# An audio-tower layer on 8 cores: second group's inputs loaded ahead of weights, TensorE fed a tile of ones while it waits, and rounding left to an int16 write

## The chip, the cores and the metric

One Trainium2 chip, all 8 cores, each with an eighth of the batch and the same program. The metric is the device time in microseconds (us) of the slowest core; lower is better.

## The reference

Input `x` is (64, 96, 512), float32. Three stages with residuals:

```python
# 1 token attention, per batch element: q, k, v are 32 channels x 512 positions each
weight = softmax(einsum('bct,bcs->bts', q * scale, k * scale), axis=-1)
h = einsum('bts,bcs->bct', weight, v)                        # (64, 32, 512)
# 2 grouped-query attention, 16 query and 4 key/value heads of 128, RMS norm and rotary on q and k, causal over 32 rows
h = h + attn(layernorm(h), Wq, Wk, Wv, qn_w, kn_w) @ Wo.T
# 3 feed-forward with ternary weights
def quantize(w):
    gamma = mean(abs(w)); return clip(round(w / (gamma + 1e-8)), -1, 1)
x1, x2 = z @ quantize(w1).T, z @ quantize(w2).T              # z = layernorm(h), 512 -> 1408
h = h + (sigmoid(x1) * x2) @ quantize(w3).T                  # 1408 -> 512
```

## The kernel before

A core has 8 batch elements, in 2 groups of 4. Products that need float32 accuracy are split: an operand becomes a high part (rounded by a cast) and a low part (operand minus high part), and TensorE (PE) multiplies high x high, high x low and low x high.

**Token stage** (span 0 to 57 us). For each element m, `rows(m, half)` (L877) multiplies q by k into four PSUM banks, two per half; VectorE (DVE) takes row maxima (`maxima`, L601), splits them and releases `turn_max(m)` (L891), a transpose on PE; ScalarE (ACT) copies the result into the operand tile (`take_max`, L422) and PE forms the scores again the other way round, maximum already subtracted (`cols(m, i)`, L898, four per m); ACT takes exponentials (`exps`, L426); GpSimd (POOL) sums them (`sum_exps`, L333). The element loop on PE is written out at L1063: `rows` of element m+2 stand between the `cols` of element m, so `rows(4, 0)`, the first of the second group, stands in the pass of m = 2, between `cols(2, 1)` and `cols(2, 2)`.

The operand tiles `QK[g]` hold three copies of 32 channels, one under the other: high q, high q, low q against high k, low k, high k. The first group's is loaded three times from HBM (`qk_thrice`, one DMA per element, semaphores `thrice_loaded`); ACT casts it (L512, L514), and the low parts are formed by DVE (elements 0 and 3: L763, L765, L772) and by POOL (elements 1 and 2: L378, L379). The second group's is loaded once (`qk_raw`, 128 partitions), cast by ACT to `qk_high` (L516), subtracted by POOL in place (`split_low`, L328: q then k), and copied within SBUF by six DMAs of 256 KB from the queue of SP (`stack`, L267). `rows(4, 0)` waits for all six (L882).

SP's queue at the start: `qk_thrice` of element 0, the identity, `qk_thrice` of 1 to 3, `qk_raw`, weight chunk 0 (1 MB), the six copies of `stack`, v of both groups, small tables, weight chunks 1 and 2. ACT's order: casts of elements 0 to 3, cast of `qk_raw`, `take_max(0)`, then per m four `exps`, a quarter of the cast of weight chunk 0 (m = 0 to 3) or chunk 1 (m = 4 to 7) (L430), and `take_max(m + 1)`. DVE, after the first element's maxima, waits until ACT has cast all four elements, forms element 3's low parts (L770 to L772), then takes the maxima of element 1.

**Projections** (57 to 100 us). `project(n, c)` (L943) multiplies group n's normalised rows by weight chunk c, 12 matmuls. It needs both parts of chunk c (`w_split[c]`). The high part is ACT's cast (`w_high`, L437; 128x2048), the low part is DVE's `w_low` (L667) or, for chunks 2, 6 and 8, POOL's (L347). DVE's order at the boundary is: low part of chunk 0 (L773), `finish_tokens(0)` (L612), `normalise(0)`, `apply_norm(0)` (L781), low part of chunk 1 (L782), `x_low(0)` (L783), `finish_tokens(1)`, `normalise(1)`, low part of chunk 3. ACT's there is: `w_high(2)`, `x_high(0)`, `w_high(3)`.

**Feed-forward** (to the end). For each of the three matrices, in four chunks of 128x1408: ACT sums the absolute values (L463), PE totals them, DVE inverts; ACT multiplies by the inverse and adds 1.5 * 2^23, which rounds (`round_`, L466, 12 instructions); DVE subtracts that constant and takes the minimum with 1 (L687), then the maximum with -1 (L690), into the float16 tile `ternary`. `up(0)` (L1017) waits for the first 8 chunks.

Of the kernel before, what the change touches and what calls it, by code (L numbers as in the profile page):

```python
# [21 lines left out]
F16 = mybir.dt.float16  # L22
ALU = mybir.AluOpType
# [4 lines left out]
P = 128  # L28
# [33 lines left out]
MAGIC = 1.5 * 2.0 ** 23  # L62
# [36 lines left out]
def program(nc, thrice_in, qk_in, vt_in, w_in, w_ffn_in, rotary_in, norm_in, mask_in, ident_in, out):  # L99
    with ExitStack() as ctx:  # L100
# [95 lines left out]
        def read_by_dve(e):  # L196
# [24 lines left out]
        abs_summed, inv_set, rounded, topped, tern_done = (sem("abs_summed"), sem("inv_set"), sem("rounded"),  # L221
                                                           sem("topped"), sem("tern_done"))
# [39 lines left out]

        block = ctx.enter_context(nc.Block())

        @block.sync
        def _(sp):
            def stack():  # L267

                def put(third, of, src):
                    rows = slice(third * CH, (third + 1) * CH)  # L270
                    sp.dma_start(QK[1][rows, of, :, :].bitcast(FP32), src[:, of, :]).then_inc(stacked, DMA)

                sp.wait_ge(qk_high, 1)
                put(0, 0, high)
                put(1, 0, high)
                put(0, 1, high)
                put(2, 1, high)
                sp.wait_ge(q_low, 1)
                put(2, 0, raw)
                sp.wait_ge(k_low, 1)  # L280
                put(1, 1, raw)
# [11 lines left out]
            for b in range(GB):  # L293
                sp.dma_start(thrice[:, b, :, :], thrice_in[:, b]).then_inc(thrice_loaded[b], DMA)
                if b == 0:
                    sp.dma_start(ident[:, :], ident_in).then_inc(ident_loaded, DMA)
            sp.dma_start(raw[:, :, :], qk_in).then_inc(qk_loaded, DMA)
            load_w(0)
            stack()
# [27 lines left out]
        def _(pool):  # L327
# [46 lines left out]
            for g in range(NG):  # L374
                nc.gpsimd.memset(QK[g][PARTS:CONTRACT, 1, :, :].bitcast(FP32), 1.0).then_inc(const_set, 1)
            for b in (1, 2):
# [6 lines left out]
            split_low()  # L383
# [29 lines left out]
        def _(act):  # L413
# [52 lines left out]
            def round_(w, c):  # L466

                act.wait_ge(inv_set, w + 1)
                nc.scalar.activation(raw_ffn[w][:, chunk(c)], raw_ffn[w][:, chunk(c)], ACT.Copy, bias=MAGIC,  # L469
                                     scale=inv_gamma[:, w:w + 1]).then_inc(rounded, 1)  # L470

# [37 lines left out]
            for b in range(GB):  # L509
                act.wait_ge(thrice_loaded[b], DMA)  # L510
                if b == 0:
                    nc.scalar.copy(QK[0][0:PARTS, 0, b, :], thrice[:, b, 0, :]).then_inc(qk_rounded, 1)  # L512
                else:
                    nc.scalar.copy(QK[0][0:PARTS, :, b, :], thrice[:, b, :, :]).then_inc(qk_rounded, 1)  # L514
            act.wait_ge(qk_loaded, DMA)
# [667 lines left out]
```

## Time and profile before

| | us |
|---|---|
| median of 3 runs | 179.68 |
| the runs | 179.47, 179.68, 187.96 |
| the profiled execution: its own time | 179.72 |
| its span (first to last instruction, slowest core) | 177.9 |
| spans of the eight cores | 175.3 to 177.9 |

The span leaves out what lies around the first and last instruction (1.8 us here). All rows below are of core 4, the slowest, unless they say otherwise. PE is TensorE's matmul side, PEld its weight loads, SPq the DMA-issuing queue of SP. A row of the timeline has start, duration, engine, line, operation, tile written <- tiles read, shape, count, and in brackets how long the engine was idle before and what released it.

### The profile page before, as it was taken

The page shows a single profiled execution, that of the slowest core. Times are in us where ns is not written, and L with a number is a line of the kernel's source. Part 1 is how long each engine was busy: PE and PEld are TensorE (multiplying, and loading weights), DVE is VectorE, ACT ScalarE, POOL GpSimd, SP SyncE. Part 2 cuts the span into 40 slices and gives each one's busy share as a digit, 9 for nine tenths or more (in the row PEclk, how much of TensorE's full clock was granted, in tenths as well). Part 3 has the DMA queues.
Part 4 walks back from the last instruction along what each step waited for, and adds up shares of the span by engine and source line. Part 5 has one row for each costly group of instructions (what it writes and reads, how often), then busy time and mean ns, then how long its engine had stood idle before and what let it go on. Part 6 is the DMA issues. An engine that isn't in the chain of part 4 may idle for free.

```text
span 177.9 us, 2491 instructions; the slowest of 8 cores (175.3 to 177.9 us)
## 1 busy us (share of the span) xinstructions
PE 152.4 (86%) x898; PEld 106.0 (60%) x898; DVE 121.8 (68%) x200; ACT 111.6 (63%) x216; POOL 83.7 (47%) x55
## 2 busy tenths in 40 slices
PE   0463975999989999999999559999999998999992
PEld 0231532643322588788688358788877887889540
DVE  0649682676768989955599994798499646674511
ACT  2346591795668446996895484989289828537200
POOL 8278684885486986987589299000100010000000
PEclk9999997599999999999999965579978999999999
DMA  5997999920033399586677992040405500000011
GB/s 148 192 305 165 129 126 302 324 98 4 2 99 136 103 339 259 186 256 217 239 236 234 279 307 70 0 162 0 162 6 181 143 0 4 0 0 4 0 59 59
DMA packets 5788, 24.62 MB, mean 138 GB/s; under 512 B 784, under 2 KB 912, under 8 KB 4496
## 3 DMA queue, kind: packets, MB, share of 16 engines
q1 hardware_dynamic: 5776, 24.46, 48.7%
q8 instruction: 7, 0.11, 0.3%
q14 instruction: 5, 0.04, 0.1%
HBM read 22.36 MB, written 0.52 MB: 129 GB/s over the span
## 4 chain that ended last, share of the span: by engine, by line
PE 53%; issue 13%; DMA 12%; DVE 10%; ACT 6%; SPq 3%; POOL 2%; POOLq 0%; DVEq 0%
DMA qk_parts<-qk_raw 6%; DMA qk_thrice<-in_qk_thrice 5%; PE proj L1037 5%; PE proj L952 4%; PE proj L1038 4%; PE proj L954 4%; PE proj L953 4%; PE act_ring L903 4%; PE proj L983 3%; DVE scores_sb L701 3%; PE tok_den L996 3%; PE proj L887 3%; PE act_ring L1052 3%; PE act_ring L1051 3%; PE tok_den L997 3%
## 5 line engine op out<-in xcount | busy, mean ns | idle before, releaser
L605 DVE TENSOR_REDUCE tok_den<-proj 128x1 f32<-128x512 f32 x32 | 20.5, 692 | 11.6 <-PE proj L887 11.5
L428 ACT ACTIVATE exps<-act_ring 128x512 f32<-128x512 f32 x32 | 18.4, 596 | 13.9 <-PE act_ring L903 13.5
L887 PE MATMUL proj<-qk_parts 96*128 96x512 f32 x32 | 14.5, 550 | 12.6 <-DVE qk_parts L765 6.6
L345 POOL TENSOR_TENSOR rstd<-var,minus_half 128x1 f32<-128x1 f32 x4 | 4.6, 1160 | 35.2 <-DVE var L627 35.2
L1037 PE MATMUL proj<-x_hi,ternary 128*128 128x128 f16 (+1 forms) x120 | 19.8, 244 | 0.6 <-DVE x_lo L733 0.5
L952 PE MATMUL proj<-w_hi,x_hi 128*128 128x512 f32 x48 | 19.8, 412 | 0.4 <-issue 0.3
L1038 PE MATMUL proj<-x_lo,ternary 128*128 128x128 f16 (+1 forms) x120 | 19.7, 244 | 0.0
L954 PE MATMUL proj<-w_hi,x_lo 128*128 128x512 f32 x48 | 19.0, 396 | 0.0
L953 PE MATMUL proj<-w_lo,x_hi 128*128 128x512 f32 x48 | 18.9, 395 | 0.0
L903 PE MATMUL act_ring<-qk_parts 98*128 98x512 f32 x32 | 16.1, 537 | 2.7 <-ACT qk_parts L424 2.1
L341 POOL TENSOR_TENSOR exp_sums<-exp_sums,exps 128x512 f32<-128x512 f32 x12 | 15.3, 1276 | 6.1 <-ACT exps L428 5.4
L670 DVE TENSOR_TENSOR w_lo<-w_raw,w_hi 128x2048 fp32r<-128x2048 f32 x7 | 17.0, 2429 | 1.3 <-ACT w_hi L442 1.3
L469 ACT ACTIVATE ffn_raw<-ffn_raw,inv_gamma 128x1408 f32<-128x1408 f32 x12 | 17.1, 1462 | 0.0
L463 ACT ACTIVATE ternary<-ffn_raw 128x1408 f16<-128x1408 f32 x12 | 16.6, 1388 | 0.6 <-DMA ffn_raw<-in_w_ffn 0.6
L887 PEld LDWEIGHTS proj<-qk_parts 96*128 96x128 f32 x32 | 7.9, 264 | 15.2 <-issue 8.8
L350 POOL TENSOR_TENSOR w_lo<-w_raw,w_hi 128x2048 fp32r<-128x2048 f32 x3 | 15.9, 5306 | 0.7 <-ACT w_hi L442 0.7
L455 ACT ACTIVATE squares<-proj 128x128 f32<-128x128 f32 x40 | 10.7, 301 | 8.1 <-PE proj L954 8.1
L903 PEld LDWEIGHTS act_ring<-qk_parts 98*128 98x128 f32 x32 | 6.9, 224 | 14.7 <-ACT exps L428 9.1
L442 ACT CAST w_hi<-w_raw 128x2048 fp32r<-128x2048 f32 x8 | 15.4, 1922 | 0.0
L359 POOL TENSOR_TENSOR roped<-rope_cos,rope_sin 128x512 f32<-128x512 f32 x8 | 12.4, 1548 | 5.5 <-DVE rope_sin L655 5.5
L341 POOL TENSOR_TENSOR exp_sums<-exps 128x512 f32<-128x512 f32 x8 | 11.3, 1418 | 4.7 <-ACT exps L428 4.7
L983 PE MATMUL proj<-probs_t,v 32*128 32x128 f32 x64 | 9.6, 360 | 4.2 <-DVE probs_t L713 4.2
(134 smaller groups left out, 347.8 us busy)
## 6 DMA issues: line engine op xcount, KB each, us to landing
w_raw<-in_w_attn SPq DMA_DIRECT2D x10, 1024.0 KB, 5.8
ffn_raw<-in_w_ffn SPq DMA_DIRECT2D x12, 704.0 KB, 8.8
qk_thrice<-in_qk_thrice SPq DMA_DIRECT2D x4, 384.0 KB, 6.7
qk_parts<-qk_high SPq DMA_DIRECT2D x4, 256.0 KB, 6.3
qk_raw<-in_qk SPq DMA_DIRECT2D x1, 512.0 KB, 10.3
qk_parts<-qk_raw SPq DMA_DIRECT2D x2, 256.0 KB, 10.4
v_t<-in_v_t SPq DMA_DIRECT2D x2, 256.0 KB, 11.4
out<-ffn_raw SPq DMA_DIRECT2D x2, 256.0 KB, 2.0
```

The lines of the kernel that those rows point to most:

```text
L341: nc.gpsimd.tensor_tensor(SUM[m][:, :], before[:, :], exp_tile(m, i)[:, :], ALU.add).then_inc(summed, 1)
L428: nc.scalar.activation(exp_tile(m, i)[:, :], bank[:, :], ACT.Exp, scale=TOK_SCALE).then_inc(ring_read, 1)
L469: nc.scalar.activation(raw_ffn[w][:, chunk(c)], raw_ffn[w][:, chunk(c)], ACT.Copy, bias=MAGIC, scale=inv_gamma[:, w:w + 1]).then_inc(round ...
L605: ins = nc.vector.reduce_max(row_max[:, m, 2 * half + i:2 * half + i + 1], PB[2 * half + i][:, :], AX.X)
L670: nc.vector.tensor_tensor(w_lo[s][:, :], w_raw[s][:, :], w_hi[s][:, :].bitcast(FP32), ALU.subtract).then_inc(w_split[j], 1)
L887: ins = nc.tensor.matmul(PB[t][:, :], QK[g][0:PARTS, 0, b, t * P:(t + 1) * P], QK[g][0:PARTS, 1, b, :], start=True, stop=True)
L903: nc.tensor.matmul(bank[:, :], QK[g][:, 1, b, i * P:(i + 1) * P], QK[g][:, 0, b, :], start=True, stop=True).then_inc(ring_full, 1)
L952: nc.tensor.matmul(bank[:, :], xh[n][:, k, :], high, start=(k == 0), stop=False)
L953: nc.tensor.matmul(bank[:, :], xh[n][:, k, :], low, start=False, stop=False)
L954: ins = nc.tensor.matmul(bank[:, :], xl[n][:, k, :], high, start=False, stop=(k == KD - 1))
L1037: nc.tensor.matmul(dst, w, x2h[:, k, n0 * P:n1 * P], start=(k == 0), stop=False)
L1038: ins = nc.tensor.matmul(dst, w, x2l[:, k, n0 * P:n1 * P], start=False, stop=(k == KD - 1))
```

## The change

1. **Loads.** `qk_raw` is issued right behind element 0's `qk_thrice`. The six copies stand ahead of weight chunk 0. Two of them are issued by ACT right after its cast of `qk_raw`, which now stands behind the cast of element 0; a third (low q) is issued by ACT after the cast of element 3. SP keeps three. POOL splits `qk_raw` before it forms the low parts of elements 1 and 2.
2. **Casts.** ACT casts no quarter of a weight chunk in m = 0 to 3; the four quarters of m = 4 to 7 are chunk 0's; chunk 1 is cast whole after the last exponential, ahead of chunk 2. On DVE the low part of chunk 0 moves to where chunk 1's stood, and chunk 1's behind `finish_tokens(1)`.
3. **Ones.** PE multiplies the 128x128 tile of ones (float32) by itself: 14 times before the first `rows`, 6 times before `turn_max(0)`, which now stands ahead of `rows(1, 0)`, and once in each pass m = 0 to 3. The results are not used. The wait for the identity moves behind `rows(0, 1)`.
4. **Rounding.** ACT's 12 `round_` are gone. DVE's first instruction multiplies by the inverse, takes the minimum with 1 and writes int16; its second takes the maximum with -1 and writes float16 over it.

```diff
@@ SP
+        def put(engine, third, of, src):
+            rows = slice(third * CH, (third + 1) * CH)
+            engine.dma_start(QK[1][rows, of, :, :].bitcast(FP32), src[:, of, :]).then_inc(stacked, DMA)
                 sp.wait_ge(qk_high, 1)
-                put(0, 0, high)
-                put(1, 0, high)
-                put(0, 1, high)
-                put(2, 1, high)
-                sp.wait_ge(q_low, 1)
-                put(2, 0, raw)
+                put(sp, 1, 0, high)
+                put(sp, 2, 1, high)
                 sp.wait_ge(k_low, 1)
-                put(1, 1, raw)
+                put(sp, 1, 1, raw)
...
                 if b == 0:
+                    sp.dma_start(raw[:, :, :], qk_in).then_inc(qk_loaded, DMA)
                     sp.dma_start(ident[:, :], ident_in).then_inc(ident_loaded, DMA)
-            sp.dma_start(raw[:, :, :], qk_in).then_inc(qk_loaded, DMA)
+            stack()
             load_w(0)
-            stack()
@@ POOL
+            pool.wait_ge(const_set, NG)
+            split_low()
+            pool.wait_ge(k_low, 1)
             for b in (1, 2):
...
-            split_low()
             pool.wait_ge(ones_set, 2)
@@ ACT
                     nc.scalar.copy(QK[0][0:PARTS, 0, b, :], thrice[:, b, 0, :]).then_inc(qk_rounded, 1)
+                    act.wait_ge(qk_loaded, DMA)
+                    nc.scalar.copy(high[:, :, :].bitcast(F32R), raw[:, :, :]).then_inc(qk_high, 1)
+                    act.wait_ge(qk_high, 1)
+                    put(act, 0, 0, high)
+                    put(act, 0, 1, high)
                 else:
                     nc.scalar.copy(QK[0][0:PARTS, :, b, :], thrice[:, b, :, :]).then_inc(qk_rounded, 1)
-            act.wait_ge(qk_loaded, DMA)
-            nc.scalar.copy(high[:, :, :].bitcast(F32R), raw[:, :, :]).then_inc(qk_high, 1)
+            act.wait_ge(q_low, 1)
+            put(act, 2, 0, raw)
             take_max(0)
...
-                        w_high_quarter(m // KD, m % KD)
+                        if m >= GB:
+                            w_high_quarter(0, m - GB)
...
+            w_high(1)
             w_high(2)
             x_high(0)
@@ DVE
-                nc.vector.tensor_scalar(tern[:, w, chunk(c)], raw_ffn[w][:, chunk(c)], -MAGIC, 1.0, ALU.add, ALU.min
+                whole = tern[:, w, chunk(c)].bitcast(I16)
+                nc.vector.tensor_scalar(whole, raw_ffn[w][:, chunk(c)], inv_gamma[:, w:w + 1], 1.0, ALU.mult, ALU.min
                                         ).then_inc(topped, 1)
                 dve.wait_ge(topped, n)
-                nc.vector.tensor_scalar(tern[:, w, chunk(c)], tern[:, w, chunk(c)], -1.0, None, ALU.max
-                                        ).then_inc(tern_done, 1)
+                nc.vector.tensor_scalar(tern[:, w, chunk(c)], whole, -1.0, None, ALU.max).then_inc(tern_done, 1)
...
-            w_low(0)
             finish_tokens(0)
...
             apply_norm(0, h1[0][:, :], xn[:, :], xn_done)
-            w_low(1)
+            w_low(0)
             x_low(0)
             finish_tokens(1)
+            w_low(1)
             normalise(1, h1[1][:, :], 1.0)
             w_low(3)
@@ PE
-            pe.wait_ge(ident_loaded, DMA)
+            def keep_busy(count):
+                for _ in range(count):
+                    nc.tensor.matmul(OUT[:, 0:P], ones[:, :], ones[:, :], start=True, stop=True)
+
             pe.wait_ge(ones_set, 2)
+            keep_busy(14)
             pe.wait_ge(const_set, NG)
             rows(0, 0)
             rows(0, 1)
+            pe.wait_ge(ident_loaded, DMA)
+            keep_busy(6)
+            turn_max(0)
             rows(1, 0)
-            turn_max(0)
             rows(1, 1)
             for m in range(M):
+                if m < GB:
+                    keep_busy(1)
```

## Rows read from the trace of the kernel before

**Rows 1.** The page: PE's busy share in tenths, 40 slices of 4.45 us.
```profile
PE   0463975999989999999999559999999998999992
```

**Rows 2.** The chain that ended last: start, us, what.
```profile
60.97 0.24 PE proj L953
...
114.04 0.43 PE tok_den L997
```

**Rows 3.** Timeline, core 4, 0 to 36 us.
```profile
6.63 2.04 PE L887 MATMUL proj<-qk_parts 96*128 96x512 f32 x4 [6.63 <-DVE qk_parts L765]
6.74 1.04 ACT L514 CAST qk_parts<-qk_thrice 96x1024 fp32r<-96x1024 f32 x1 [1.48 <-DMA qk_thrice<-in_qk_thrice]
...
13.36 1.04 ACT L516 CAST qk_high<-qk_raw 128x1024 fp32r<-128x1024 f32 x1
13.43 2.96 DVE L772 TENSOR_TENSOR qk_parts<-qk_thrice,qk_parts 32x512 fp32r<-32x512 f32 x2 [2.68 <-ACT qk_parts L514]
14.43 0.57 ACT L424 CAST qk_parts<-act_ring 2x512 fp32r<-2x512 f32 x1
14.43 2.57 SPq L271 DMA_DIRECT2D qk_parts<-qk_high  x4
...
20.51 0.57 ACT L424 CAST qk_parts<-act_ring 2x512 fp32r<-2x512 f32 x1
...
28.81 1.22 PE L887 MATMUL proj<-qk_parts 96*128 96x512 f32 x2 [2.67 <-DMA qk_parts<-qk_raw]
```

**Rows 4.** Stretches: us; PE, PEld, DVE, ACT, POOL busy; granted PE clock; DMA share; GB/s.
```profile
10.00:15.00 5.00, 2.93 (x8) 1.55 (x8) 2.22 (x5) 3.67 (x4) 3.39 (x4) 1.00 0.82 283
...
18.00:28.00 10.00, 7.64 (x24) 3.83 (x23) 6.77 (x16) 6.79 (x12) 7.75 (x7) 1.00 1.09 128
```

**Rows 5.** Timeline, core 4, 36 to 64 us.
```profile
36.10 0.57 ACT L424 CAST qk_parts<-act_ring 2x512 fp32r<-2x512 f32 x1
...
55.33 1.89 ACT L442 CAST w_hi<-w_raw 128x2048 fp32r<-128x2048 f32 x1
...
56.82 2.28 DVE L670 TENSOR_TENSOR w_lo<-w_raw,w_hi 128x2048 fp32r<-128x2048 f32 x1
...
57.54 1.07 PE L927 MATMUL proj<-exp_sums,ones 128*32 128x512 f32 x8
...
59.62 0.70 DVE L616 STREAM_TRANSPOSE den_t<-proj 128x512 f32<-128x512 f32 x1
...
59.80 0.47 PE L952 MATMUL proj<-w_hi,x_hi 128*128 128x512 f32 x1 [0.34 <-issue]
```

**Rows 6.** Timeline of DVE, then of POOL, 60 to 110 us.
```profile
62.12 0.69 DVE L625 BATCH_NORM_STATS2 stats<-h 128x6 f32<-128x512 f32 x1
...
93.88 5.00 DVE L701 TENSOR_TENSOR scores_sb<-scores_sb,rms_inv 128x512 f32<-128x512 f32 x1
...
93.25 5.08 POOL L350 TENSOR_TENSOR w_lo<-w_raw,w_hi 128x2048 fp32r<-128x2048 f32 x1
...
106.23 4.56 POOL L350 TENSOR_TENSOR w_lo<-w_raw,w_hi 128x2048 fp32r<-128x2048 f32 x1
```

**Rows 7.** Stretches, columns as in rows 4.
```profile
29.00:30.00 1.00, 1.00 (x3) 0.76 (x4) 0.00 (x0) 0.00 (x0) 0.00 (x0) 0.50 1.05 387
...
132.00:134.00 2.00, 2.00 (x6) 1.62 (x5) 1.97 (x4) 2.00 (x3) 0.00 (x0) 0.50 0.01 4
```

**Rows 8.** Groups by line: busy, mean ns | idle before.
```profile
L605 DVE TENSOR_REDUCE tok_den<-proj 128x1 f32<-128x512 f32 x32 | 20.5, 692 | 11.6 <-PE proj L887 11.5
L687 DVE TENSOR_SCALAR ternary<-ffn_raw 128x1408 f16<-128x1408 f32 x12 | 10.6, 884 | 1.6 <-ACT ffn_raw L469 1.6
L690 DVE TENSOR_SCALAR ternary<-ternary 128x1408 f16<-128x1408 f16 x12 | 6.3, 527 | 0.4
```

**Rows 9.** Timeline of DVE, 132 to 144 us: first of six clip pairs, and what follows them.
```profile
132.44 0.89 DVE L687 TENSOR_SCALAR ternary<-ffn_raw 128x1408 f16<-128x1408 f32 x1
...
143.80 0.69 DVE L727 TENSOR_TENSOR h<-tok_out,h 128x512 f32<-128x512 f32 x1 [3.09 <-PE tok_out L1001]
```

More of the change, by code:

```diff
@@ L22 @@
 F16 = mybir.dt.float16
+I16 = mybir.dt.int16
 ALU = mybir.AluOpType
@@ L61 @@
 NBANKS = 4
-MAGIC = 1.5 * 2.0 ** 23
 GATES = ((0, 4, 0, 1), (4, 5, 0, 2), (5, 7, 0, 2), (7, 9, 0, 2), (9, 11, 0, 2), (0, 4, 1, 2))
@@ L220, in program @@
         x2n_done, x2h_done = sem("x2n_done"), sem("x2h_done")
-        abs_summed, inv_set, rounded, topped, tern_done = (sem("abs_summed"), sem("inv_set"), sem("rounded"),
-                                                           sem("topped"), sem("tern_done"))
+        abs_summed, inv_set, topped, tern_done = sem("abs_summed"), sem("inv_set"), sem("topped"), sem("tern_done")
         gate_full, tanhed, gated, hid_hi, hid_lo = sem("gate_full"), sem("tanhed"), sem("gated"), sem("hid_hi"), sem("hid_lo")
@@ L267, in stack @@
             def stack():
-                def put(third, of, src):
-                    rows = slice(third * CH, (third + 1) * CH)
-                    sp.dma_start(QK[1][rows, of, :, :].bitcast(FP32), src[:, of, :]).then_inc(stacked, DMA)
                 sp.wait_ge(qk_high, 1)
-                put(0, 0, high)
-                put(1, 0, high)
-                put(0, 1, high)
-                put(2, 1, high)
-                sp.wait_ge(q_low, 1)
-                put(2, 0, raw)
+                put(sp, 1, 0, high)
+                put(sp, 2, 1, high)
                 sp.wait_ge(k_low, 1)
-                put(1, 1, raw)
+                put(sp, 1, 1, raw)
             def load_w(j):
@@ L464, in abs_sum @@
                                      ).then_inc(abs_summed, 1)
[L466 to L470, printed above, removed]
             def take_turned(n, c):
@@ L557, in _ @@
             take_turned(1, 3)
-            round_(0, 0)
             w_high(8)
@@ L565, in _ @@
             w_high(9)
-            round_(0, 1)
-            round_(0, 2)
-            round_(0, 3)
             abs_sum(1, 0)
@@ L576, in _ @@
             for c in range(FFN_CHUNKS):
-                round_(1, c)
-            for c in range(FFN_CHUNKS):
                 abs_sum(2, c)
@@ L581, in _ @@
             x2_high(1)
-            round_(2, 0)
             hidden_high(0)
-            round_(2, 1)
             for s in range(1, len(GATES)):
@@ L587, in _ @@
                 hidden_high(s)
-                if s in (1, 4):
-                    round_(2, 2 + s // 4)
         @block.vector
@@ L685, in clip @@
                 n = FFN_CHUNKS * w + c + 1
-                dve.wait_ge(rounded, n)
-                nc.vector.tensor_scalar(tern[:, w, chunk(c)], raw_ffn[w][:, chunk(c)], -MAGIC, 1.0, ALU.add, ALU.min
+                dve.wait_ge(inv_set, w + 1)
+                whole = tern[:, w, chunk(c)].bitcast(I16)
+                nc.vector.tensor_scalar(whole, raw_ffn[w][:, chunk(c)], inv_gamma[:, w:w + 1], 1.0, ALU.mult, ALU.min
                                         ).then_inc(topped, 1)
                 dve.wait_ge(topped, n)
-                nc.vector.tensor_scalar(tern[:, w, chunk(c)], tern[:, w, chunk(c)], -1.0, None, ALU.max
-                                        ).then_inc(tern_done, 1)
+                nc.vector.tensor_scalar(tern[:, w, chunk(c)], whole, -1.0, None, ALU.max).then_inc(tern_done, 1)
             def take_scores(n):
```

## The prediction

> **What bounds the kernel now.** I read the page first. PE is busy 90% or more from 53 to 98 us and again from 107 us to the end, so delays made there go to the end, and work taken from another engine there is worth nothing by itself [rows 1]. The loose part is the start. I read it in the timeline. ACT releases the element loop with `take_max(0)` at 14.43 us, straight behind the casts of element 3's input and of `qk_raw`, whose DMAs land last. DVE cannot take element 1's maxima until element 3's low parts are formed (13.43 + 2.96 us), so `take_max(1)` comes at 20.51. In the pass of m = 2 PE stands 2.67 us, until 28.81, for the six copies in SBUF [rows 3]. Then it runs at half clock (granted 0.50: the 1.2 GHz level) for a while [rows 7]. `take_max(4)` comes at 36.10 [rows 5].
>
> The second place is the boundary to the projections. After its last exponential ACT casts chunk 2 (55.33), DVE forms chunk 1's low part (56.82 to 59.10), and `project(0, 0)` starts at 59.80 [rows 5]. From there PE is full.
>
> **Loads (part 1).** The amount to land before the element loop can run is the same: four times 393 KB, 64 KB, and 524 KB of `qk_raw`, 2.16 MB. Its last piece was cast at 13.36 [rows 3]. What changes is which piece is last: now element 3's. `qk_raw` should land between 6.74, when the second batch of 393 + 64 KB did, and some 3 us later; I take 8.0. ACT casts it (1.04), SP and ACT issue four copies (2.57 for four by one queue, 0.64 each). POOL then splits it, and only after that forms the low parts of elements 1 and 2.
>
> Element 3's input lands at 13.4 if the copies take nothing from it. Copies in SBUF ran at 128 GB/s with the DMAs full [rows 4]; ACT's first two are 524 KB, 4.1 us of all DMA time, and they now run from another queue beside the loads still open. So 13.4 to 17.5, and I take 15.2, since about half of the loads' bytes should be through when the copies begin. Then on ACT: cast 1.04, issue of the third copy 0.64, `take_max(0)` at 16.9 instead of 14.43, 2.5 us later. DVE: element 3's low parts start at 16.3; the 2.96 us held some waiting for POOL, of which less is left, so I take 1.9, to 18.2 instead of 16.39. Everything to `take_max(1)` moves by that: 20.51 + 1.8 = 22.3.
>
> From there I gain. `take_max(1)` to `take_max(4)` took 36.10 - 20.51 = 15.6 us for three passes, with the wait and the slow clock in it. A pass without either has DVE's four maxima as its bound, 4 x 0.69 [rows 8] and the small splits, about 3.1 us, since ACT no longer has a quarter of a cast in it; I take 3.3. Three make 9.9, `take_max(4)` at 32.2: 3.9 us earlier. Is the wait for the copies gone? Before, chunk 0's 1.05 MB went ahead of them, 3.7 us at 283 GB/s [rows 4]. Without it they are there at 28.8 - 3.7 = 25.1 us, and PE now asks for them half a pass after `take_max(2)`, at 22.3 + 3.3 + 1.8 = 27.4. It is hidden by 2.3 us. What would be late next is chunk 0 for its quarter in m = 4: 25.1 + 3.7 = 28.8, needed past 34. The whole part is worth -5.7 us if element 3 lands at 13.4 and -1.6 at 17.5; value -3.9.
>
> The Trainium skill (DMA: Bandwidth & Descriptors, Issuing engines are not separate DMA queues) says that DMAs started by different engines run on the same 16 DMA engines and interleave, and that a second issuer only saves the issue time. By it ACT's copies delay element 3 for as long as both are open, and the value is nearer to -1.6 than to -5.7. No row here shows two queues at once.
>
> **Ones (part 3).** The rows have no 128-column float32 product. The nearest is the float32 one of 512 columns, four side by side in 1.07 us [rows 5], so at most 0.27 us for 128 columns at the fast level and twice that at the slow one; and at least a fourth of it. Fourteen end at 1.1 + 7.5 = 8.6 us at the latest, well under it if they run fast; `rows(0, 0)` started at 6.63 [rows 3]. Up to 2 us late on PE, but what it feeds (element 0's maxima) is not needed before 16.9, so it costs nothing; the cover is the late `take_max(0)`, and without it it would cost these 2 us. What they bring is a fast clock for the first four `rows`, for the same reason worth nothing: PE then waits for POOL (a quarter of the 5.08 us of its 2048-column subtraction [rows 6] is 1.3 for each 512 columns: the split from 9.1 to 11.7, element 1's low parts to 14.3), and from 15.5 to 16.9 again for ACT, and I expect it to be back at the slow level when the loop begins. The four single products add at most 0.5 us each to a pass that PE does not bound at the fast level. Sum 0, ends -1.0 (the clock holds through the first pass) and +1.0.
>
> **Casts (part 2).** At the boundary, in the old times: ACT casts chunk 1 from 55.33 and then chunk 2, 1.89 each [rows 5], to 59.1, and `x_high(0)` ends at 59.7. DVE forms chunk 0's low part where chunk 1's was, to 59.10, `x_low(0)` to 60.4, so `project(0, 0)` starts 0.65 later. Then `finish_tokens(1)`, 59.62 to 62.12 before [rows 5, 6], 2.5 us, now to 62.9, and only then chunk 1's low part. POOL meanwhile starts chunk 2's at 59.1, and that takes 4.56 undisturbed. DVE's subtraction of two tiles in SBUF does not run beside POOL's: `scores_sb` took 5.00 us from 93.88 where POOL's subtraction ran from 93.25 for 5.08 [rows 6]. So DVE begins at 63.7 and ends 2.2 later, at 65.9. PE has done `project(0, 0)` (12 x 0.235 from 60.45) at 63.3 and stands 2.6 us. Before, `project(0, 1)` began at 62.6. Cost +3.3 us, on the full path. With POOL out of the way it would be +2.5; nothing on ACT or PE hides it, as all of `project(0, c)` are behind it in PE's order.
>
> **The clock at that wait.** After its idle of 2.67 us PE worked at 0.50 [rows 3, 7]. The new one is as long. Half clock costs 0.43 against 0.24 us a matmul [rows 2]; a dense stretch at 0.50 as that from 131 to 134.5 [rows 7] has 8 such, 8 x 0.19 = 1.5 us, and a second such stretch would double it. Ends 0 and +3.0; I take +1.6.
>
> **Rounding (part 4).** ACT loses 12 instructions, all beside a full PE [rows 1]: 0. DVE's first instruction (0.884) gets a pointer operand and int16 output, its second (0.527) int16 input [rows 8]; no row has int16. Packed as before, the pair stays near 1.4 to 1.6 us. At one element at a time (a 512-column DVE pass is 0.69, 2048 columns 2.28, so 1408 columns are 1.62 [rows 5, 6]) a pair takes 3.24. Six pairs begin at 132.44 and DVE is next needed at 143.80 [rows 9], so a pair may take 1.89 before anything is late. Value 0, other end 6 x (3.24 - 1.89) = +8.1.
>
> The Trainium skill (VectorE: DVE Perf Modes, What auto-detection actually checks) says that the mode follows from the width of the tensors and their place, not from the kind of number. By it the sum stays 0; the unpacked pair is then excluded. No row here shows it.
>
> **Sum.** -3.9 + 0 + 3.3 + 1.6 + 0 = +1.0 us on a profiled execution of 179.72, whose own time is at the median of 179.68: 180.7 us. A measurement of this kernel tells about 2%, 3.6 us, from no change. The forecast is no change.
>
> **Rivals.**
> - *The clock holds at the new wait.* Matmuls before and after it are dense. -3.9 + 3.3 = -0.6: 179.1 us. Against it: the earlier idle, as long, was followed by 0.50. Chance 0.2, still within.
> - *The start gains fully.* Element 3's input lands at 13.4, the ones keep PE at the fast level through the first passes, and the low part of chunk 1 slips in ahead of POOL's: -5.7 - 1.0 + 2.5 = -4.2: 175.5 us. For it: the DMAs are not full in 10 to 15 us (share 0.82). Chance 0.13, faster.
> - *Copies ahead of element 3 (the other side).* The two queues share by turns, the copies being slow in every DMA engine, and element 3 lands at 17.5 or later: `take_max(0)` at 19.2, -1.6. With two slow-clock stretches: -1.6 + 3.3 + 3.0 = +4.7: 184.4 us. It decides from a landing at 16.5 us. Chance 0.15.
> - *The int16 write loses the packed modes*: +8.1 + 1.0: 188.8 us. Chance 0.05, slower.
> - *The ones do nothing.* Float32 products of ones don't raise the clock or it falls before the loop: as forecast, 180.7, and part of it.
>
> **How the numbers follow.** Forecast 0.47, its neighbour 0.2, full start 0.13, copies ahead 0.15, int16 0.05. Faster by over 2%: 0.13 and a little of the neighbour, 0.16. Slower: 0.15 and 0.05, 0.20. Within: 0.64. Range 176.5 to 184.4: from the terms' inner ends (-5.0 + 3.3 - 1.0 = -2.7, and half of the full-start case) to the copies-ahead case; outside are the int16 case and half of the full start.
>
> **What would show it.** Right: `take_max(0)` at 16 to 18 us, no idle of PE before the first `rows` of element 4, `take_max(4)` near 32, PE idle 2 to 3 us ahead of `project(0, 1)` on DVE's low part of chunk 1, granted clock 0.50 behind it, DVE's clip pair near 1.5 us. Wrong: `take_max(0)` at 14 or at 19, no idle at `project(0, 1)`, a clip pair over 1.9 us, or a gain in the feed-forward stage.

## The result and the profile after

The changed kernel takes 182.27 us (median of 10 runs) against 179.68 for the kernel before beside it: ratio 1.0143, 95% interval 1.0104 to 1.0182. The interval excludes 1, so it is slower, by 1.4%, which is within the 2%. The forecast was 180.7. Some executions of every kernel here run several per cent longer than the rest (187.96 us in the table of the kernel before); every ratio is of the others alone, and casts_only had too few of those for one. The profiled execution took 183.67 us, 1.4 above the median of its kernel, so from here on times inside the kernel are given as means over the eight cores, each from the start of the core's span, and single rows serve to show the mechanism.

On the page of the changed kernel, PE's busy share and its granted clock, 40 slices of 4.5 us each:
```profile
PE   7494698999988669999999919999999998999992
PEclk9967569999999987999999985569987999999999
```
Against [rows 1] PE is busy from the first slice (the ones), the hole in slices 6 and 7 is nearly gone, and there is a new one at 59 to 68 us (slices 14 and 15), with the clock lowered in slices 15 and 16. It is lowered from 9 to 27 us too (slices 3 to 6).

The timeline of core 3, the slowest, at the start (start, duration, engine, line, operation, output and input, and in brackets the idle time before and what ended it), for comparison with [rows 3, 5]:
```profile
8.76 2.05 PE L878 MATMUL proj<-qk_parts 96*128 96x512 f32 x4 [2.30 <-DVE qk_parts L756]
...
14.22 0.58 SPq L283 DMA_DIRECT2D w_raw<-in_w_attn  x1
...
15.02 1.25 POOL L378 TENSOR_TENSOR qk_parts<-qk_thrice,qk_parts 32x512 fp32r<-32x512 f32 x1
...
16.32 2.08 PE L878 MATMUL proj<-qk_parts 96*128 96x512 f32 x4 [2.79 <-POOL qk_parts L378]
...
16.46 0.56 ACTq L265 DMA_DIRECT2D qk_parts<-qk_raw  x1
...
17.53 2.35 DVE L763 TENSOR_TENSOR qk_parts<-qk_thrice,qk_parts 32x512 fp32r<-32x512 f32 x2 [4.66 <-ACT qk_parts L512]
19.81 2.47 DVE L595 TENSOR_REDUCE tok_den<-proj 128x1 f32<-128x512 f32 x4
...
21.24 1.19 PE L878 MATMUL proj<-qk_parts 96*128 96x512 f32 x2 [1.56 <-DVE tok_den L595]
...
30.32 0.73 PE L878 MATMUL proj<-qk_parts 96*128 96x512 f32 x2 [0.70 <-DMA qk_parts<-qk_raw]
...
35.36 0.57 ACT L422 CAST qk_parts<-act_ring 2x512 fp32r<-2x512 f32 x1
```
DVE reaches element 1's maxima (L595) only behind element 3's low parts (L763), and these only behind ACT's late cast of element 3. The `rows` of element 2 (21.24) wait for DVE's maxima of element 1; those of element 4 (30.32) wait 0.70 us for the copies in SBUF. The last of the six copies was issued by ACT at 16.46, behind SP's load of weight chunk 0 (14.22), and landed at 30.28. `take_max(4)` is the last row.

The pass from `take_max(1)` to `take_max(2)` on that core, as one stretch (columns as in [rows 4]):
```profile
23.79:27.88 4.09, 4.00 (x15) 2.55 (x15) 2.68 (x7) 2.85 (x6) 3.02 (x3) 0.76 0.99 241
```
PE is busy nearly all of it, at a granted clock of 0.76.

The same core at the boundary to the projections, for comparison with [rows 5, 6]:
```profile
54.62 3.69 ACT L440 CAST w_hi<-w_raw 128x2048 fp32r<-128x2048 f32 x2
...
58.39 4.58 POOL L346 TENSOR_TENSOR w_lo<-w_raw,w_hi 128x2048 fp32r<-128x2048 f32 x1 [2.48 <-ACT w_hi L440]
...
59.62 0.47 PE L943 MATMUL proj<-w_hi,x_hi 128*128 128x512 f32 x1 [0.86 <-DVE x_lo L631]
...
61.94 3.19 DVE L660 TENSOR_TENSOR w_lo<-w_raw,w_hi 128x2048 fp32r<-128x2048 f32 x1
...
65.18 0.50 PE L943 MATMUL proj<-w_hi,x_hi 128*128 128x512 f32 x1 [2.52 <-DVE w_lo L660]
```
Chunk 1's low part on DVE (L660) is handed out at 61.94 while POOL's subtraction runs to 62.97, and ends at 65.13. PE stands 2.52 us for it; on the other cores it is 2.52 to 2.55. In stretches of that core (columns as in [rows 4]) the granted clock falls behind the wait, as behind the old one [rows 7]:
```profile
65.20:68.00 2.80, 2.80 (x10) 2.25 (x11) 2.73 (x4) 0.00 (x0) 1.79 (x1) 0.77 1.02 274
68.00:70.00 2.00, 2.00 (x6) 1.57 (x5) 1.48 (x4) 0.56 (x5) 0.75 (x1) 0.50 0.95 318
```
On core 2, with the same wait, it stays:
```profile
65.20:68.00 2.80, 2.80 (x14) 2.27 (x13) 2.28 (x7) 1.15 (x8) 0.84 (x1) 1.00 1.02 306
68.00:70.00 2.00, 2.00 (x12) 1.64 (x11) 1.75 (x5) 1.64 (x10) 1.97 (x2) 1.00 0.18 65
```

The table cuts each profiled execution at the same events on each core and gives the mean of eight: `take_max(0)`; from it to `take_max(1)`; three passes to `take_max(4)`; three more to `take_max(7)`; from there to the first product of `project(0, 0)`; from that to `x_high(1)`, which comes behind all of `project(0, c)`; and the rest of the span. The other kernels are described under the experiments.

| kernel | take 0 | to 1 | 1 to 4 | 4 to 7 | 7 to project | project to x_high(1) | rest | span |
|---|---|---|---|---|---|---|---|---|
| before | 14.15 | 5.67 | 15.68 | 13.68 | 10.17 | 9.67 | 107.61 | 176.62 |
| changed | 16.06 | 6.49 | 11.23 | 13.56 | 10.70 | 13.79 | 107.27 | 179.09 |
| casts_again | 13.86 | 5.67 | 15.34 | 13.63 | 10.70 | 13.44 | 107.74 | 180.39 |
| no_ones | 15.79 | 6.66 | 10.82 | 13.55 | 10.70 | 13.39 | 107.37 | 178.30 |
| wait_ones | 16.37 | 6.43 | 10.93 | 13.56 | 10.70 | 12.48 | 107.46 | 177.93 |
| sp_copies | 15.51 | 6.85 | 11.04 | 13.56 | 10.70 | 13.58 | 107.09 | 178.34 |
| dve_back | 15.32 | 6.71 | 10.85 | 13.56 | 20.50 | 11.54 | 108.08 | 186.57 |
| order_back | 15.89 | 6.28 | 10.93 | 13.56 | 10.17 | 9.66 | 107.38 | 173.88 |
| order_back_again | 16.33 | 6.27 | 10.89 | 13.56 | 10.17 | 9.66 | 107.64 | 174.52 |
| order_back_no_ones | 15.58 | 6.67 | 10.75 | 13.55 | 10.17 | 9.66 | 107.72 | 174.09 |
| start_order | 13.47 | 9.31 | 10.84 | 13.56 | 10.16 | 9.66 | 107.63 | 174.64 |

First two lines: the start gains 1.9 + 0.8 - 4.45 = -1.7 us by `take_max(4)`, and the boundary loses 0.5 + 4.1. The two other columns shrink by 0.1 and 0.3; the latter, "rest", runs from 106.7 to 108.1 over the eight cores of the changed kernel alone. Together that is +2.5, beside +2.6 between the medians.

DVE's two groups of the clip, for comparison with [rows 8] (busy us, mean ns of one, idle before):
```profile
L679 DVE TENSOR_SCALAR ternary<-ffn_raw,inv_gamma 128x1408 int16<-128x1408 f32 x12 | 11.3, 944 | 0.0
L682 DVE TENSOR_SCALAR ternary<-ternary 128x1408 f16<-128x1408 int16 x12 | 6.3, 527 | 0.4
```
A pair is 1.47 us.

### The profile page after: what moved, and what is told of

Read it like the earlier page. It is cut to its first block, busy times and chain, and to the rows that moved or that the text cites. A ratio compares the mean times of both kernels' runs of the same rounds, so it can differ in the third digit from the quotient of the medians.

```text
span 181.8 us, 2574 instructions; the slowest of 8 cores (176.9 to 181.8 us)
## 1 busy us (share of the span) xinstructions
PE 159.1 (88%) x946; PEld 114.5 (63%) x946; DVE 122.0 (67%) x200; ACT 95.1 (52%) x201; POOL 78.7 (43%) x55
## 4 chain that ended last, share of the span: by engine, by line
PE 49%; DMA 15%; DVE 14%; issue 12%; ACT 6%; SPq 1%; POOLq 0%; POOL 0%; DVEq 0%
DMA qk_parts<-qk_raw 8%; DMA qk_thrice<-in_qk_thrice 7%; PE proj L1028 4%; PE proj L1029 4%; PE proj L943 4%; PE proj L944 4%; PE proj L945 4%; PE proj L974 3%; PE act_ring L894 3%; ACT w_hi L440 3%; DVE scores_sb L692 3%; PE tok_den L987 3%; PE act_ring L1043 3%; PE act_ring L1042 3%; PE tok_den L988 2%
## 5 line engine op out<-in xcount | busy, mean ns | idle before, releaser
L595 DVE TENSOR_REDUCE tok_den<-proj 128x1 f32<-128x512 f32 x32 | 20.5, 691 | 7.6 <-PE proj L878 7.6
L943 PE MATMUL proj<-w_hi,x_hi 128*128 128x512 f32 x48 | 20.6, 428 | 3.4 <-DVE w_lo L660 2.5
L944 PE MATMUL proj<-w_lo,x_hi 128*128 128x512 f32 x48 | 19.7, 409 | 0.0
L878 PE MATMUL proj<-qk_parts 96*128 96x512 f32 x32 | 12.8, 501 | 7.4 <-POOL qk_parts L378 2.8
L660 DVE TENSOR_TENSOR w_lo<-w_raw,w_hi 128x2048 fp32r<-128x2048 f32 x7 | 17.3, 2467 | 1.3 <-ACT w_hi L440 1.3
L440 ACT CAST w_hi<-w_raw 128x2048 fp32r<-128x2048 f32 x9 | 17.2, 1923 | 0.0
L894 PE MATMUL act_ring<-qk_parts 98*128 98x512 f32 x32 | 15.2, 511 | 0.8 <-ACT exps L426 0.7
L346 POOL TENSOR_TENSOR w_lo<-w_raw,w_hi 128x2048 fp32r<-128x2048 f32 x3 | 14.2, 4740 | 2.5 <-ACT w_hi L440 2.5
L355 POOL TENSOR_TENSOR roped<-rope_cos,rope_sin 128x512 f32<-128x512 f32 x8 | 10.3, 1294 | 9.1 <-DVE rope_sin L645 9.1
L943 PEld LDWEIGHTS proj<-w_hi,x_hi 128*128 128x128 f32 x48 | 9.4, 195 | 6.9 <-DVE w_lo L660 3.0
L878 PEld LDWEIGHTS proj<-qk_parts 96*128 96x128 f32 x32 | 7.2, 239 | 9.8 <-issue 4.7
L1028 PEld LDWEIGHTS proj<-x_hi,ternary 128*128 128x128 f16 x120 | 11.7, 98 | 1.7 <-DVE x_lo L724 0.7
```

Of the source, the lines that this page charges most:

```text
L440: nc.scalar.copy(w_hi[s][:, :], w_raw[s][:, :]).then_inc(w_high_done, 1)
L595: ins = nc.vector.reduce_max(row_max[:, m, 2 * half + i:2 * half + i + 1], PB[2 * half + i][:, :], AX.X)
L660: nc.vector.tensor_tensor(w_lo[s][:, :], w_raw[s][:, :], w_hi[s][:, :].bitcast(FP32), ALU.subtract).then_inc(w_split[j], 1)
L878: ins = nc.tensor.matmul(PB[t][:, :], QK[g][0:PARTS, 0, b, t * P:(t + 1) * P], QK[g][0:PARTS, 1, b, :], start=True, stop=True)
L894: nc.tensor.matmul(bank[:, :], QK[g][:, 1, b, i * P:(i + 1) * P], QK[g][:, 0, b, :], start=True, stop=True).then_inc(ring_full, 1)
L943: nc.tensor.matmul(bank[:, :], xh[n][:, k, :], high, start=(k == 0), stop=False)
```

## The experiments

Every kernel below computes all of the reference. In the short diffs lines with + and - are against the kernel named.

**Undoing the casts' order: order_back**, against the changed kernel. The first half stands on ACT, the second on DVE.
```
                         if m >= GB:
-                            w_high_quarter(0, m - GB)
+                            w_high_quarter((m - GB) // 2, 2 * (m % 2))
                         if m + 1 < M:
                             take_max(m + 1)
+                    if i == 3 and m >= GB:
+                        w_high_quarter((m - GB) // 2, 2 * (m % 2) + 1)
-            w_high(1)
...
+            w_low(0)
             finish_tokens(0)
...
-            w_low(0)
+            w_low(1)
             x_low(0)
             finish_tokens(1)
-            w_low(1)
```


> The changed kernel with the casts and low parts in the old place: ACT casts all eight quarters of chunks 0 and 1 inside the loop, two in each of the passes 4 to 7 (one of them behind the last exponential of the pass), and DVE's order is that of the kernel before. The early loads, the ones and the int16 rounding stay. My theory: the wait and its clock go (-4.1), and project(0, 0) starts some 0.6 us earlier than in the changed kernel, so 177.5 us. Rival (ACT bounds the passes 4 to 7, and the second quarter costs 0.6 us in each): 180 us.

Measured: 177.39 us, ratio to the kernel before 0.9872 (0.981 to 0.9935). Core 3 at the boundary:
```profile
54.17 2.28 DVE L661 TENSOR_TENSOR w_lo<-w_raw,w_hi 128x2048 fp32r<-128x2048 f32 x1
...
55.28 5.64 POOL L346 TENSOR_TENSOR w_lo<-w_raw,w_hi 128x2048 fp32r<-128x2048 f32 x1 [1.31 <-ACT w_hi L440]
...
57.16 0.47 PE L944 MATMUL proj<-w_hi,x_hi 128*128 128x512 f32 x1 [0.33 <-issue]
```
DVE comes first now, and it is POOL that takes 5.64 instead of 4.58, which nobody waits for (in the kernel before it took 6.27 in the same place). The passes 4 to 7 are as long with two quarters as with one (13.56), since ACT had idle time behind the last exponential of a pass (0.77 us behind that of m = 4 and 0.78 behind that of m = 5, on core 3 of the changed kernel; a quarter of a cast takes 0.61). The whole boundary is back at 10.17 + 9.66. My theory holds, its rival doesn't.

**DVE's order alone: dve_back**, the second half of that diff.

> The changed kernel with one edit on DVE alone: w_low(0) is formed right after the loop over elements again and w_low(1) ahead of x_low(0), as in the kernel before. My theory (the move of w_low(1) behind finish_tokens(1) costs about 2.5 us of PE idle ahead of project(0, 1), and the clock that falls there about 1.6 us more): both go, PE has no idle over 0.5 us ahead of project(0, 1), and the time is 182.3 - 4.1 = 178.2 us. Rival (the low part was late because ACT casts chunk 1 late, not because of DVE's order): w_low(1) now waits for ACT's cast and holds x_low(0), project(0, 0) starts 2 us later and the time stays at 182.

Measured: 191.15 us, 1.064 (1.0565 to 1.0714). Both theories missed, by 13 and 9 us. Core 1:
```profile
52.80 2.29 DVE L660 TENSOR_TENSOR w_lo<-w_raw,w_hi 128x2048 fp32r<-128x2048 f32 x1 [7.42 <-ACT w_hi L431]
...
55.01 0.71 DVE L606 STREAM_TRANSPOSE den_t<-tok_den 128x512 f32<-128x512 f32 x1
...
60.82 4.73 POOL L346 TENSOR_TENSOR w_lo<-w_raw,w_hi 128x2048 fp32r<-128x2048 f32 x1
61.06 6.63 DVE L660 TENSOR_TENSOR w_lo<-w_raw,w_hi 128x2048 fp32r<-128x2048 f32 x1
61.20 1.12 PE L927 MATMUL proj<-ident,xn 128*128 128x128 f32 x4 [6.28 <-DVE xn L622]
...
67.61 0.68 DVE L631 TENSOR_TENSOR x_lo<-proj,x_hi 128x512 fp32r<-128x512 f32 x1
```
I had looked at the place where chunk 1's low part went and not at the one that chunk 0's came from. Chunk 0's last quarter is now cast in the last pass, so `w_low(0)` ahead of `finish_tokens(0)` holds DVE for 7.42 us, and with it the totals and the norm: the first `den_t` starts 7.13 us behind `take_max(7)` on every core, where the changed kernel has 1.10. That is 6.0 of the 9.8 us by which `project(0, 0)` starts later (column "7 to project", 20.50 beside 10.70). The other 3.8 come from the second moved line: `w_low(1)` now stands ahead of `x_low(0)`, meets POOL's subtraction and takes 6.63 us, and only then (67.61) are the rows' low parts formed that `project(0, 0)` needs. So the rival was right that chunk 1's low part would hold `x_low(0)`, but what it met there was POOL, and neither theory had the wait for chunk 0. The two halves of the change's part 2 belong together: with its casts, DVE's order could not stay. order_back avoids both waits: chunk 0 is cast by the pass of m = 5, and chunk 1 inside the loop, so that its low part starts ahead of POOL's subtraction.

**The casts alone on the kernel before: casts_only**, and once more as casts_again.
```
-                        w_high_quarter(m // KD, m % KD)
+                        if m >= GB:
+                            w_high_quarter(0, m - GB)
...
+            w_high(1)
             w_high(2)
```
and DVE's order as in the changed kernel.

> The kernel before with only the part on the casts: ACT casts one quarter of chunk 0 in each of the passes 4 to 7 and chunk 1 whole behind the loop; DVE forms w_low(0) ahead of x_low(0) and w_low(1) behind finish_tokens(1). My theory: +3.3 for the later project(0, 0) and the wait of project(0, 1) and +1.6 for the clock, 184.6 us; PE idle 2.5 us ahead of project(0, 1). Rival (the passes 0 to 3 gain what the cast of a quarter cost there, 4 x 0.6 us): 182.2 us. Second rival (the loss lies in the start and not here): 180 us.

> The kernel before with only the part on the casts, once more, since the first measurement of it gave no ratio. Expected as before by my theory: 184.6 us; by what its first profile shows (PE idle 2.53 us on all eight cores ahead of project(0, 1), take_max(4) no earlier than in the kernel before): 183.5 to 184.5 us.

casts_only gave no ratio; its profiled execution took 183.53 us, with PE idle 2.53 to 2.55 us ahead of `project(0, 1)`. casts_again gave 183.73 us, 1.0224 (1.0176 to 1.0272), where 184.6 was expected. PE idles 2.53 to 2.56 us ahead of `project(0, 1)` on all cores. By the table the part costs 0.53 + 3.77 at the boundary and gives at most 0.3 back in the passes 1 to 4: the rival by which ACT's quarters cost 0.6 us in each early pass falls for that kernel, in which the wait for the copies still stands in the third pass. Whether they cost something where that wait is gone was not tried: no run has the new loads with the quarters left in the passes 0 to 3.

**Is it POOL or the order on DVE: low_first**, against the changed kernel.
```
             x_low(0)
-            finish_tokens(1)
             w_low(1)
+            finish_tokens(1)
```


> The changed kernel, with DVE's low part of chunk 1 ahead of finish_tokens(1) instead of behind it. My theory (a subtraction of two tiles in SBUF on DVE gets nowhere while POOL's runs, and POOL's on chunk 2 starts 1 us before it): it starts 2.5 us earlier and ends within 0.5 us of where it ended, at POOL's end + 2.2; the record shows over 5 us for it, PE still waits 2.5 us ahead of project(0, 1), and finish_tokens(1) comes 2.5 us later: 182.3 to 184.5 us. Rival (only the order on DVE made it late): it takes 2.3 us, the wait is gone, 178 to 180 us.

Measured: 184.12 us, 1.0238 (1.0182 to 1.0294). The profiled execution took 186.52, 2.4 more, but the intervals used here are the same on all its cores (5.68 to 5.71 us for the low part, its end 2.15 behind POOL's). Core 1:
```profile
58.17 4.59 POOL L346 TENSOR_TENSOR w_lo<-w_raw,w_hi 128x2048 fp32r<-128x2048 f32 x1 [2.49 <-ACT w_hi L440]
...
59.22 5.68 DVE L660 TENSOR_TENSOR w_lo<-w_raw,w_hi 128x2048 fp32r<-128x2048 f32 x1
...
65.68 0.76 PE L943 MATMUL proj<-w_hi,x_hi 128*128 128x512 f32 x1 [3.24 <-DVE den_t L606]
```
Handed out 2.5 us earlier against the start of `project(0, 0)` than in the changed kernel, it still ends 2.14 us behind POOL (62.76 to 64.90; there 62.97 to 65.13; in dve_back 65.55 to 67.69). So within the reach of POOL's subtraction it is that one, not the place in DVE's order, that sets its end. My theory holds in this and in the time. The wait of 2.5 us that it named became 3.24: `project(0, 1)` now also waits for `den_t` (L606), which is queued behind the low part.

**The clock at the wait: wait_ones**, against the changed kernel.
```
+                if (n, c) == (0, 1):
+                    pe.wait_ge(h1_done, 1)
+                    keep_busy(12)
                 if n == 0:
                     pe.wait_ge(w_split[c], 1)
```


> The changed kernel, with twelve more products of ones on TensorE between project(0, 0) and its wait for chunk 1's low part (0.19 us each at the fast level, so 2.3 of the 2.5 us of that wait). My theory (the wait of 2.5 us lets the clock fall, which costs 1.6 us behind it): PE is busy up to project(0, 1), the clock behind it stays at 1.0, 182.3 - 1.6 = 180.7 us; project(0, 1) starts no later. Rival (the clock falls for another reason, or the ones don't hold it): 182.3 us and a granted clock of 0.5 to 0.6 in the window behind the wait.

Measured: 181.81 us, 1.0116 (1.0042 to 1.019), beside 1.0143 for the changed kernel: 0.5 us less, where 1.6 was expected, and the intervals overlap, so the times alone don't decide. The profile does. Stretches of core 3:
```profile
62.00:66.00 4.00, 4.00 (x22) 3.34 (x21) 3.68 (x5) 0.31 (x3) 2.37 (x1) 1.00 1.01 301
66.00:70.00 4.00, 4.00 (x21) 3.29 (x20) 3.47 (x9) 2.34 (x17) 2.01 (x3) 1.00 0.87 255
```
From `project(0, 0)` to `x_high(1)` it takes 12.47 to 12.49 us on all eight cores. In the changed kernel it takes 12.49 on the one core where the clock stayed, and 13.81 to 14.03 on the other seven. The mean span of the eight cores is 1.16 us shorter (177.93 beside 179.09). So the wait itself is worth 12.48 - 9.67 = 2.8 us and the clock behind it 1.55 where it falls, 1.3 in the mean. Where it fell is also shown by casts_again: three cores at 12.47 to 12.49, five at 14.00 to 14.05. In the five profiles with this wait and no ones in it (the changed kernel, casts_only, casts_again, no_ones, sp_copies) the clock fell on 28 of 40 cores; with the ones it fell on none of eight.

**The ones: no_ones**, the changed kernel without `keep_busy`, and **order_back_no_ones**.

> The changed kernel without any product of ones on TensorE; nothing else changes. My theory: the ones bring and cost nothing that reaches the end: 182.3 us within 1, take_max(0) at the same time, the first pass as long. Rival (they keep the clock up in the first passes): the first pass at the slow level is 1 to 2 us longer, 183.5 to 184.5 us. Second rival (their single products and the late first rows cost time): 181 us.

> As order_back, without any product of ones. In the changed kernel their removal changed nothing (182.4 beside 182.3 us). My theory: also nothing here, 177.4 us within 0.7. Rival (they hid behind the loss at the boundary, and pay where that is gone): 178.5 us or more.

Measured: 182.36 us, 1.0137 (1.0063 to 1.021), and 177.58 us, 0.9878 (0.9856 to 0.9901). Both as expected: no effect that can be measured. They do work where they stand. PE on core 0 of the changed kernel:
```profile
6.41 1.17 PE L878 MATMUL proj<-qk_parts 96*128 96x512 f32 x4
...
14.37 1.44 PE L878 MATMUL proj<-qk_parts 96*128 96x512 f32 x4 [3.68 <-POOL qk_parts L378]
...
19.25 1.19 PE L878 MATMUL proj<-qk_parts 96*128 96x512 f32 x2 [2.17 <-DVE tok_den L595]
```
and on core 3 without them:
```profile
7.82 2.04 PE L878 MATMUL proj<-qk_parts 96*128 96x512 f32 x4 [7.82 <-DVE qk_parts L756]
...
20.46 1.19 PE L878 MATMUL proj<-qk_parts 96*128 96x512 f32 x2 [2.00 <-DVE tok_den L595]
```
On seven of the eight cores of the changed kernel the first four products of `rows` take 1.17 instead of 2.04; on core 3, where PE idled 2.30 us between the ones and them, they take 2.05. But then PE idles 3.7 and 2.2 us for POOL and DVE, and at 19 to 20 us two products take 1.19 in both kernels. The rival that they shorten the first passes falls: 11.23 us with them and 10.82 without, 10.93 and 10.75 in the other pair. If anything they cost 0.2 to 0.4 there, but the other kernels with ones scatter from 10.84 to 11.32, and from `take_max(0)` to `take_max(1)` the kernels with ones are 0.2 to 0.4 us shorter in the same two pairs.

**The copies' queue: sp_copies**, against the changed kernel: SP issues all six, in the old order, ACT none.

> The changed kernel with all six copies issued by SP, behind its loads, and none by ACT. My theory (copies on a second queue take DMA time from element 3's input, which lands 1 to 2 us later for it): the last cast of an input comes at 13.2 us on average over the cores instead of 14.9, take_max(0) near 15, the copies are there a little later but still hidden, take_max(4) 1 us earlier, 181.3 us. Rival (the copies take the same DMA time whoever issues them): the last cast stays within 0.4 us of 14.9 and the time at 182.3.

Measured: 181.87 us, 1.0128 (1.0075 to 1.0182). The last cast of an input starts at 14.44 us in the mean, where the changed kernel has 14.99, and kernels with the same loads and copies have 14.25 (dve_back) to 15.30 (wait_ones). The expected 13.2 is missed. The rival's bound (within 0.4 of 14.9) is missed too, by 0.06, but the difference lies inside what one execution and the next show, and between start_order and start_order_sp it has the other sign (14.55 and 14.96). Who issues the copies makes no difference to element 3 that could be measured. That it lands late because copies run beside it is argued and not shown: `qk_raw` now also goes ahead of it, and no run keeps the copies back until it has landed. One thing the edit did change, and the expectation had it the other way round: with all six copies ahead of weight chunk 0, the last one lands at 23.4 us in the mean, against 27.2 in the changed kernel, whose sixth copy ACT issues 2.2 us behind SP's load of that chunk. PE asks for it near 28.5, so it gained nothing here but took away the remaining waits of 0.31 and 0.70 us on two cores. The Trainium skill (DMA: Bandwidth & Descriptors, Issuing engines are not separate DMA queues) says that DMAs of different issuers share the same 16 engines; the landing of element 3 agrees, 14.44 beside 14.99 us; the order of the issues is another matter, 23.4 beside 27.2.

**Another order at the start: start_order**, against order_back, and **start_order_sp** with the copies on SP.
```
 ACT:  +                if b == GB - 1:
       +                    take_max(0)
                        act.wait_ge(thrice_loaded[b], DMA)
                    ...
       -            take_max(0)
 POOL: -            split_low()
       -            pool.wait_ge(k_low, 1)
                    for b in (1, 2):
       +                if b == 2:
       +                    pool.wait_ge(parts_done[1], 2)
       +                    split_low()
       +                    pool.wait_ge(k_low, 1)
 DVE:  -                if m == 0:
       +                if m == 1:
                            dve.wait_ge(qk_rounded, GB)
```


> From order_back, with the start in another order: ACT takes the first turned maxima (take_max(0)) ahead of the cast of element 3's input, POOL forms the low parts of element 1 before it splits qk_raw and those of element 2 behind it, and DVE forms those of element 3 behind the maxima of element 1. My theory (the first two passes are held by the late cast of element 3 on ACT, by its low parts on DVE ahead of element 1's maxima, and by POOL's split ahead of element 1's low parts): take_max(0) at 14 instead of 15.9 us on average, take_max(1) at 19.5 to 20.5 instead of 22.2, the copies still hidden, the whole 2 us shorter than order_back: 175.5 us. Rival (the copies, which now start 2.6 us later, hold the first rows of element 4): PE idle over 1 us there, take_max(4) within 0.5 us of order_back's 33.1, and 177.4 us.

> As start_order, with all six copies issued by SP. In the changed kernel that move left take_max(0) 0.6 us earlier and take_max(1) where it was. My theory: the low parts' copies no longer hold ACT (0.64 us of issue and a wait for POOL's split), worth 0 to 0.7 us against start_order. Rival (six issues in a row by one queue bring the last copy later than the loop needs it): 0.5 to 1 us slower than start_order.

> order_back once more, on the same chip as its two variants, so that they are compared with it and not with another chip's runs: 177.4 us and a ratio of 0.987 to the kernel before, within 0.006.

Measured, on one chip: start_order 178.41 us, 0.9924 (0.99 to 0.9948); start_order_sp 178.01, 0.9897 (0.9873 to 0.992); order_back_again 177.84, 0.9913 (0.9878 to 0.9948). My theory failed: `take_max(0)` comes 2.4 us earlier, as said, and all of it is lost before `take_max(1)`, which comes at 22.78 us (22.17 in order_back, 22.60 in order_back_again). 175.5 us was expected, and start_order is no faster than order_back_again. The rival named the copies, and it isn't they either: PE does not wait for them on any core. Core 3 of start_order:
```profile
17.78 1.25 POOL L379 TENSOR_TENSOR qk_parts<-qk_thrice,qk_parts 32x512 fp32r<-32x512 f32 x1
...
19.11 1.59 POOL L380 TENSOR_TENSOR qk_parts<-qk_thrice,qk_parts 32x512 fp32r<-32x512 f32 x1
...
20.75 1.22 PE L882 MATMUL proj<-qk_parts 96*128 96x512 f32 x2 [3.23 <-POOL qk_parts L380]
...
22.20 1.05 PE L890 MATMUL act_ring<-ident,max_hi_lo 128*2 128x128 f32 x4
```
Element 1's maxima are split at 18.8 us (DVE L603), but their turn stands behind the `rows` of element 2 in PE's order, and those wait for element 2's low parts, now last on POOL. On all eight cores PE stands 1.9 to 3.2 us for them. In order_back and in the changed kernel the same `rows` stand 0.6 to 2.4 us for DVE's maxima of element 1 instead, which are queued behind element 3's low parts. So the new order took that wait away and put POOL's six subtractions of 1.26 us, one behind the other, in its place. That reading is from rows; an order without POOL's share wasn't tried. start_order_sp is 0.4 us faster than start_order, within the 0 to 0.7 expected but also within the scatter; order_back_again is where it was expected (0.9913, 0.987 within 0.006).

## Why the prediction was right, and where it missed

The forecast was no change at 180.7 us, in 176.5 to 184.4; 182.27 lies in it, 1.6 us above. By its steps:

- **Loads, -3.9: the term that was mis-sized; it measured -1.7** (by `take_max(4)`, with the quarters gone from these passes and the ones in them). The mechanism is there. The wait for the copies is gone on six cores (0.31 us are left on core 1, 0.70 on core 3), but with less cover than I had worked out: the last copy lands at 27.2 us in the mean (24.8 to 30.3), not at 25.1, because I had counted all six copies ahead of chunk 0, and the sixth is issued behind it. `take_max(0)` came at 16.06 us (predicted 16.9) and `take_max(1)` at 22.55 (22.3); that the second fits is luck, as the stretch between them took 6.49 where I had 5.4. Then the three passes took 11.23 us instead of 9.9: 4.38, 3.51 and 3.33, where I took 3.3 for each. I had worked out the first pass as if DVE bounded it, but PE runs much of it at the slow level. On all cores PE is busy for some 95% of it or more, at a granted clock of 0.55 to 0.76, and the pass takes 4.62 us on the core with 0.55 and 4.09 and 4.06 on the two with 0.76. The passes are 1.3 of the 2.2 us that are missing; what else than PE's level may have lengthened the first was not isolated. Another 0.6 is that I measured from core 4, whose `take_max(4)` at 36.10 [rows 5] was the latest of eight; their mean is 35.50. The value for the landing of element 3 (15.2, taken midway between two ends) was good in the mean: the cast that waits for it starts at 14.99, on single cores from 13.6 to 16.5. On core 3 it starts at 16.45, close to the point of the copies-ahead rival, and that core ends last.
- **Ones, 0: right, and for the reason given.** They bring the fast level for the first `rows` on seven of eight cores, PE then waits for POOL, and PE is slow when the loop begins. My fear that they cost up to 1 us in the passes has at most 0.4 behind it.
- **Casts at the boundary, +3.3: right.** `project(0, 0)` starts 0.53 us later than before by the distance from `take_max(7)` (I had 0.65), and the wait costs 2.8 (2.65). PE's idle was 2.52 to 2.55 on all cores where 2.6 was said, and low_first showed that POOL's subtraction sets it.
- **The clock at that wait, +1.6: right in size**, up to 1.55 where it falls; seven of eight cores have it. The count of 8 slow matmuls was borrowed from a stretch of the feed-forward stage, so that it fits this closely is in part luck. The rival in which it holds is what core 2 did. The two cases are one kernel's cores, not two outcomes of which one comes true.
- **Rounding, 0: right.** 1.47 us a pair (1.4 to 1.6 was said). The rest of the span is 107.27 us against 107.61, and 107.74 in casts_again, with the old rounding; the other kernels with the new one have 107.09 to 108.08. No run changes the rounding alone. The Trainium skill (VectorE: DVE Perf Modes, What auto-detection actually checks) says that the mode follows from the width, the steps and the place of the tensors; 944 and 527 ns beside 884 and 527 [rows 8] agree.

With -1.7 in the place of -3.9 the sum is +3.2 with the clock fallen on all cores, +2.9 with its mean; less the 0.5 by which two other columns shrank, that is the +2.5 of the table. The forecast of no change held, though the kernel moved by 2.6 us where +1.0 was forecast. The range held because its upper side had been built from the copies-ahead case. What I did not see is that the gain and the loss could be separated: order_back keeps the first and drops the second, 4.4 to 4.9 us below the changed kernel's median in its two measurements.

## What to carry to other kernels

When a cast is moved out of a busy loop, look at every instruction that consumes its result, both at its new place and at the one that it leaves: here the new order stalled PE for 2.5 us, and the half undone one for 6.3. Ask of each step at a boundary whether there is an idle stretch of the same engine a little earlier. ACT had one behind the last exponential of most passes. Putting the quarters there kept the gain of the start and lost nothing at the boundary, and the kernel was about 1% faster than the one before (order_back twice and order_back_no_ones, 0.987 to 0.991). Warming TensorE, a second issuing queue and an earlier first step at the start gave nothing that could be measured; in the first and the last of these another engine held the same stretch.

## What the runs showed of the hardware

- A subtraction of two SBUF tiles on DVE, handed out while POOL's ran, ended 2.14 to 2.16 us after POOL's end, whether it had been handed out 1.0, 3.5 or 4.5 us before it (records of 3.19, 5.68 and 6.63 us, against 2.28 undisturbed). In order_back, where DVE was first and ran for 1.2 us more, POOL's took 5.64 instead of 4.58. Which of the two is handed out first decides who pays, and the wait is in the record's duration, not in the idle time ahead of it.
- The same 2.5 us of idle PE, in one execution, let the granted clock fall (to 0.50 on core 3 of the changed kernel) on some cores and not on others: one of eight stayed in the changed kernel, three in casts_again. Ones in that idle time kept all eight at 1.00 (2.4 GHz). What tells the cores apart stays open.
- A granted clock of 1.00 in a stretch doesn't say that PE runs at its fast level. In no_ones it reads 1.00 from 7 to 24 us on core 3, while four products of 512 columns take 2.04 us at 7.82; the same four take 1.17 on core 0 of the changed kernel. The durations are to be read beside the column.
